# Attention with an expert layer: parts of q and k stored once and replicated on loading, values 72 wide, the last chain in two parts

### Which function is being tuned?

```python
x = L0_attn_x
xn = layernorm(x)
q, k, v = (xn @ Wqkv + bqkv) split by 3, heads of 8
scores = q @ k.T / sqrt(8) - slope[h] * abs(pos_q - pos_k)
s = softmax(scores) @ v, heads joined, @ Wout + bout
xn2 = layernorm(xn) * gamma + beta
w, idx = top_k(softmax(xn2 @ gate_w), 2), w normalized
g = silu(sum over the two experts of w * (gelu(xn2 @ w1 + b1) @ w2 + b2) + xn)
out = x + s * g
```

### What does the change do?

Each of the three parts of q and k is stored once, in an order of (group, parity, dimension, pair) that the weights' permuted columns produce; a feature load writes runs of 3, 2 and 1 part rows, eighteen loads a group in place of six. Values take 72 columns per key tile in place of 96. The remainder of q and k after the first part is taken by VectorE straight from PSUM, ScalarE rounds the second part, and ScalarE normalizes batch 3. Half of `diag`, `wout`, `bout` and `b2`, loaded among the first constants before, are loaded after the first maxima. The last output, with its projection, runs as two halves, and the term with `bout` is added into the residual ahead of it. The layout of `qf` is changed from (pair, variant) to (variant, pair). The diff, cut to its core:

```diff
+QUERY_RUNS = ((0, 3), (3, 2), (5, 1))
-FEATURE_LOADS = 6
+FEATURE_LOADS = 18
-VG = 96
+VG = GH * VH
+SPARE = 32 - VW
...
-        q_dram = nc.dram_tensor("q_dram", (B, NH, HD, len(QK_PARTS), L), BF16, kind="Internal").ap()
-        k_dram = nc.dram_tensor("k_dram", (B, NH, HD, len(QK_PARTS), L), BF16, kind="Internal").ap()
+        q_dram = nc.dram_tensor("q_dram", (B, 3, HG, 2, HD, 2, L), BF16, kind="Internal").ap()
+        k_dram = nc.dram_tensor("k_dram", (B, 3, HG, 2, HD, 2, L), BF16, kind="Internal").ap()
-        vg = sb("vg", [P, HG, KT * VG])
+        vg = sb("vg", [P, HG, KT * VG + SPARE])
...
-                             (earlier_sb[:], earlier), (count_sb[:], counting), (wout_sb[:], Wout),
-                             (bout_bc[:], bout.partition_broadcast(P)),
-                             (b2_bc[:], b2.rearrange("e d -> (e d)").partition_broadcast(P))):
+                             (earlier_sb[:], earlier), (count_sb[:], counting)):
                 sp.dma_start(dst, src).then_inc(late_in, 16)
             load_bias_rows(slice(0, 2), late_in)
             sp.dma_start(ahead_sb[:], ahead).then_inc(late_in, 16)
-            sp.dma_start(diag[:], slope_diag).then_inc(late_in, 16)
+            sp.dma_start(diag[:, 0:NH // 4], slope_diag[:, 0:NH // 4]).then_inc(late_in, 16)
 
             def load_features(b, hg):
 
                 for half in range(2):
-                    rows = slice(64 * half, 64 * half + QK_ROWS)
-
-                    def of(dram):
-                        heads = dram[bass.ds(b, 1), hg * GH:(hg + 1) * GH]
-                        return heads.rearrange("o (s e) d n q -> e (d n) (o s) q", e=2)[half]
-                    for v in (AFTER, BEFORE):
-                        sp.dma_start(qf[rows, hg, :, v], of(q_dram)).then_inc(feat_in[hg], 16)
-                    sp.dma_start(kf[rows, hg], of(k_dram)).then_inc(feat_in[hg], 16)
+                    for first, count in QUERY_RUNS:
+                        rows = slice(64 * half + first * HD, 64 * half + (first + count) * HD)
+                        part = QK_PARTS[first][0]
+                        q = q_dram[bass.ds(b, 1), part, hg, half].rearrange("o d s q -> o d (s q)").broadcast_to([count, HD, 2 * L])
+                        k = k_dram[bass.ds(b, 1), 0:count, hg, half].rearrange("o n d s q -> (o n) d (s q)")
+                        for v in (AFTER, BEFORE):
+                            sp.dma_start(qf[rows, hg, v].rearrange("r s q -> r (s q)"), q).then_inc(feat_in[hg], 16)
+                        sp.dma_start(kf[rows, hg].rearrange("r s q -> r (s q)"), k).then_inc(feat_in[hg], 16)
...
-            for b in range(B):
-                k_first = a_place["k", b, 1] + 1
-                for s, n, done, count in ((0, 0, a_read, k_first), (1, 2, a_read, k_first),
-                                          (0, 1, mid_ready, 2 * b + 1), (1, 1, mid_ready, 2 * b + 2),
-                                          (0, 2, q_split, b + 1), (1, 0, k_split, b + 1)):
-                    sp.wait_ge(done, count)
-                    rows = [i for i, part in enumerate(QK_PARTS) if part[0] == n]
-                    src = parts[b][1][:, 0:len(rows)] if s else parts[b][0][:, n:n + 1].broadcast_to([P, len(rows), L])
-                    sp.dma_start((q_dram, k_dram)[s][b, :, :, rows[0]:rows[-1] + 1].rearrange("h d n q -> (h d) n q"),
-                                 src).then_inc(proj_stored[b], 16)
-                if b == 0:
-                    sp.wait_ge(proj_stored[0], 16 * STORES)
-                    for hg in range(2):
-                        load_features(0, hg)
-                    sp.wait_ge(v_stored[0], 16)
-                    for hg in range(2):
-                        load_values(0, hg)
-            for b in range(B):
-                sp.wait_ge(proj_stored[b], 16 * STORES)
-                sp.wait_ge(v_stored[b % VT], 16 * (b // VT + 1))
...
-                    sp.dma_start(qf[row:row + 3, hg, :, :, qh * HALF:(qh + 1) * HALF],
-                                 max_dram[qh, half].unsqueeze(2).broadcast_to([3, 2, 2, HALF])
-                                 ).then_inc(max_in[(2 * hg + qh) % 4], 16)
+                    for v in (AFTER, BEFORE):
+                        sp.dma_start(qf[row:row + 3, hg, v, :, qh * HALF:(qh + 1) * HALF],
+                                     max_dram[qh, half]).then_inc(max_in[(2 * hg + qh) % 4], 16)
+
+            def store_parts(b):
+
+                k_first = 4 * (b + 1)
+                for s, n, done, count in ((0, 0, first_ready, k_first), (1, 0, first_ready, k_first),
+                                          (0, 1, mid_ready, 2 * b + 1), (1, 1, mid_ready, 2 * b + 2),
+                                          (0, 2, q_split, b + 1), (1, 2, k_split, b + 1)):
+                    sp.wait_ge(done, count)
+                    sp.dma_start((q_dram, k_dram)[s][b, n].rearrange("g e d s q -> (g e d s) q"),
+                                 parts[b][s][:, n]).then_inc(proj_stored[b], 16)
+
+            store_parts(0)
+            sp.wait_ge(proj_stored[0], 16 * STORES)
+            for hg in range(2):
+                load_features(0, hg)
+            sp.wait_ge(v_stored[0], 16)
+            for hg in range(2):
+                load_values(0, hg)
+            for b in range(1, B):
+                store_parts(b)
+            load_maxima(0, 0, 0)
+            for b in range(1, B):
+                sp.wait_ge(proj_stored[b], 16 * STORES)
+            for tile in range(VT):
+                sp.wait_ge(v_stored[tile], 16 * (B // VT))
+            load_bias_rows(slice(2, 4), rows_in)
+            for dst, src in ((diag[:, NH // 4:], slope_diag[:, NH // 4:]), (wout_sb[:], Wout),
+                             (bout_bc[:], bout.partition_broadcast(P)),
+                             (b2_bc[:], b2.rearrange("e d -> (e d)").partition_broadcast(P))):
+                sp.dma_start(dst, src).then_inc(rows_in, 16)
+            load_features(0, 2)
+            load_values(0, 2)
...
+            act.wait_ge(early_in, 16 * EARLY_LOADS)
+            for e in range(2):
+                for s in range(2):
+                    i = nc.scalar.activation(by_row(bias_rows[rows:rows + 2], e, s), by_head(bias_in[rows:rows + 2], e, s), ACT.Identity)
+            i.then_inc(bias_permuted, 1)
+            for n, scale in ((0, HD ** -0.5), (1, 1.0)):
+                for e in range(2):
+                    for s in range(2):
+                        i = nc.scalar.activation(by_row(wqk_sb[:, n], e, s), by_head(wqkv_sb[:, n * D:(n + 1) * D], e, s),
+                                                 ACT.Identity, scale=scale)
+            i.then_inc(weights_permuted, 1)
+
+            def norm_apply(b):
+
+                act.wait_ge(shift_ready, 1 if b == 0 else 2)
+                for t, x_tile in enumerate(norm_tiles(xn, b)):
+                    last = nc.scalar.activation(x_tile, x_tile, ACT.Identity, bias=shift[:, b, t:t + 1], scale=rstd[:, b, t:t + 1])
+                last.then_inc(xn_ready[b], 1)
+
+            def middle_parts(b):
+
+                for s in range(2):
+                    act.wait_ge(rest_ready, 4 * b + 3 + s)
+                    nc.scalar.activation(parts[b][s][:, 1], qk32[:, b % 2, s], ACT.Identity).then_inc(mid_ready, 1)
...
-                    if b >= 2 and c == 0:
-                        act.wait_ge((q_split, k_split)[s], b - 1)
-                    nc.scalar.activation(qk32[:, b % 2, s, cols], src, ACT.Identity, bias=bias, scale=scale)
-                    nc.scalar.activation(parts[b][s][:, 0, cols], src, ACT.Identity, bias=bias, scale=scale).then_inc(a_read, 1)
+                    bias = (bq_scaled[:, 0:1], bias_cols[:, rows + 1:rows + 2])[s]
+                    nc.scalar.activation(parts[b][s][:, 0, cols], src, ACT.Identity, bias=bias).then_inc(first_ready, 1)
+            middle_parts(B - 1)
...
+            act.wait_ge(p_free, ALL_SLOTS + 2)
+            for part in range(END_PARTS):
+                nc.scalar.activation(o_sb[:, end_cols(part)], ps[:, O_BANK, end_cols(part)],
+                                     ACT.Identity).then_inc(end_copied, 1)
...
-            def split(b):
-
-                for s in range(2):
-                    dve.wait_ge(a_read, a_place["qk"[s], b, 1] + 1)
-                    x = qk32[:, b % 2, s]
-                    nc.vector.tensor_tensor(x, x, parts[b][s][:, 0], ALU.subtract).then_inc(rest_ready, 1)
-                for s in range(2):
-                    dve.wait_ge(rest_ready, 2 * b + 1 + s)
-                    nc.vector.tensor_copy(parts[b][s][:, 1], qk32[:, b % 2, s]).then_inc(mid_ready, 1)
+            def norm_shift(i):
+
+                dve.wait_ge(rstd_ready, i + 1)
+                nc.vector.scalar_tensor_tensor(out=shift[:, i], in0=moments[:, i, :, 0], scalar=-1.0, in1=rstd[:, i],
+                                               op0=ALU.mult, op1=ALU.mult).then_inc(shift_ready, 1)
+
+            def rests(b):
+
```

(181 more changed lines are left out.)

5 lines of the change are left out of this document (1 added, 4 removed).

### Where does the old version spend its time?

How to read it: one execution, slowest core, us unless ns; L and a number is a source line. 1 busy time by engine, 2 the same in 40 slices (tenths; PEclk the granted TensorE clock), 3 DMA queues, 4 the chain that set the end, 5 groups by cost and what they waited for, 6 DMA issues and landing times.

```text
span 933.1 us, 28140 instructions
## 1 busy us (share of the span) xinstructions
PE 871.8 (93%) x11264; PEld 499.4 (54%) x11265; DVE 787.8 (84%) x1149; ACT 683.6 (73%) x1421; POOL 248.2 (27%) x256
## 2 busy tenths in 40 slices
PE   4866999998999999999999999899999999999996
PEld 2523444443454444445444444499999944444453
DVE  7988999997999999999999999844444499998773
ACT  4700888785888888888888888855555588877873
POOL 5771000002777200000000000022222267777300
PEclk9955999998999999999999999999999999998998
DMA  9997803037825032130303123022222151111051
GB/s 206 295 383 287 131 22 71 3 71 270 221 77 124 24 73 40 34 72 4 70 5 72 31 44 70 22 67 66 65 66 65 52 116 35 33 40 48 4 141 43
DMA packets 55471, 83.08 MB, mean 89 GB/s; under 512 B 9665, under 2 KB 32742, under 8 KB 55254
## 3 DMA queue, kind: packets, MB, share of 16 engines
q1 hardware_dynamic: 45192, 52.96, 24.0%
q0 software_dynamic: 9680, 28.26, 9.2%
q10 hardware_dynamic: 490, 0.29, 0.1%
HBM read 46.55 MB, written 34.93 MB: 87 GB/s over the span
## 4 chain that ended last, share of the span: by engine, by line
PE 74%; DVE 15%; DMA 4%; SPq 3%; issue 2%; POOL 1%; ACT 1%; DVEq 0%; ACTq 0%
PE ps L1199 26%; PE ps L1150 17%; DVE row_max L926 9%; PE ps L1128 9%; PE ps L1290 7%; PE ps L1299 7%; PE ps L1113 5%; SPq L466 3%; DVE w_sb L794 1%; DMA k_dram<-attn 1%; DMA qf<-max_dram 1%; DMA max_dram<-max_rows 1%; PE ps L1219 1%; PE ps L1283 1%; PE ps L1174 1%
## 5 line engine op out<-in xcount | busy, mean ns | idle before, releaser
L673 ACT ACTIVATE work<-ps 128x512 f32<-128x512 f32 x1024 | 555.3, 595 | 124.0 <-PE ps L1113 81.0
L926 DVE TENSOR_REDUCE row_max<-ps 128x1 f32<-128x1024 f32 x512 | 612.9, 1220 | 33.3 <-PE ps L1113 23.7
L1128 PE MATMUL ps<-kf,qf 60*128 60x512 bf16 (+4 forms) x1536 | 345.3, 321 | 16.4 <-DVE attn L785 8.2
L1150 PE MATMUL ps<-qf,kf 63*128 63x512 bf16 (+4 forms) x1536 | 338.5, 311 | 9.7 <-DMA qf<-max_dram 9.2
L1199 PE MATMUL ps<-work,vg 128*32 128x256 f32 x4096 | 330.0, 394 | 3.9 <-issue 3.4
L1150 PEld LDWEIGHTS ps<-qf,kf 63*128 63x128 bf16 x1536 | 92.0, 94 | 218.6 <-ACT work L673 178.6
L1113 PE MATMUL ps<-ahead_sb,diag 64*128 64x64 f16 x2560 | 194.2, 191 | 0.0
L1113 PEld LDWEIGHTS ps<-ahead_sb,diag 64*128 64x128 f16 x2560 | 160.3, 96 | 47.5 <-issue 3.9
L601 POOL DMA_DIRECT2D slot_y<-slot_out x71 | 38.4, 541 | 399.0 <-DVE slot_out L1039 398.8
L1128 PEld LDWEIGHTS ps<-kf,qf 60*128 60x128 bf16 x1536 | 106.5, 95 | 51.1 <-DVE row_max L926 22.8
L718 ACT ACTIVATE work<-ps,bias_cols 128x128 f32<-128x128 f32 x284 | 81.2, 368 | 61.9 <-PE ps L1290 61.9
(11 more groups left out here) (155 smaller groups left out, 469.2 us busy)
## 6 DMA issues: line engine op xcount, KB each, us to landing
qf<-q_dram SPq DMA_DIRECT2D x64, 192.0 KB, 5.2
kf<-k_dram SPq DMA_DIRECT2D x32, 192.0 KB, 6.0
vg<-v_dram SPq DMA_DIRECT2D x16, 384.0 KB, 7.4
slot_x<-picked POOLq DMA_DIRECT2D x1, 4608.0 KB, 15.3
slot_in<-slot_x SPq DMA_DIRECT2D x71, 64.0 KB, 1.8
slot_y<-slot_out POOLq DMA_DIRECT2D x71, 64.0 KB, 1.8
xn<-in_L_attn_x SPq DMA_DIRECT2D x8, 512.0 KB, 6.5
w_sb<-in_L_ffn_w POOLq DMA_DIRECT2D x2, 2048.0 KB
```

What stands on the lines that cost most here:

```text
L673: nc.scalar.activation(probs[:, slot % 2, h], ps[:, t % T_BANKS, :], ACT.Exp).then_inc(exp_done, 1)
L926: reduce(row_max[:, r % 2, h, qt % QT:qt % QT + 1], ps[:, pair(u):pair(u) + 2, :].rearrange("p b q -> p (b q)"), AX.X, ALU.max).then_inc(s ...
L1128: i = mm(bank[:, a - first:z - first], q[:, BEFORE if past else AFTER, :], kf[rows, hg, h // 2, a:z], start=n == 0, stop=n == len(parts_of ...
L1150: i = mm(bank[:, a - first:z - first], keys, qf[rows, hg, h // 2, AFTER if past else BEFORE, a:z], start=n == 0, stop=n == len(parts_of) - ...
```

### What were the times without the change?

| | us |
|---|---|
| median of three runs | 934.25 |
| profiled execution | 934.83 |
| its span on the core | 933.1 |
| TensorE busy | 871.8 (93%) |
| VectorE busy | 787.8 (84%) |
| ScalarE busy | 683.6 (73%) |
| GpSimd busy | 248.2 (27%) |

### What was predicted before the run?

The prediction took TensorE and VectorE to bound the kernel in turn once attention runs. The maxima's wait (4.2 us), earlier first scores (about 6) and a shorter tail (2.7) made about 13 us, giving 921 us, range 913 to 930.

### What happened to the run time?

The kernel now needs 10.3% more time.

The changed kernel took 1031.67 us (median of 4 runs, 1027.55 to 1032.96), beside 933.94 us before: a ratio of 1.103, with an interval of 1.099 to 1.108. It is 98 us slower.

What follows compares the result with a forecast made beforehand.

Steps and rivals of the forecast that it cites:

- The steady stage should stay as it is: Steady stage, between start and tail: no change in time expected.
- The maxima's wait of 4.2 us goes: Start, after thirteen slots: TensorE's wait for the first maxima, behind the last store of k, disappears, saving 4.2 us.
- First scores 6 us earlier: Start of attention: first scores begin about 6 us earlier, since values and splits end earlier.
- The tail, 2.7 us less: Last output's serial chain, 923.25 to 930.42 us: two overlapped halves without the bias take 4.5 us, 2.7 us less.
- The rival that I named: Start: issuing thirty-six feature loads, 15 us instead of 8, delays first scores; near 940 us; chance of slower 0.03.

Runs made afterwards that it cites:

- one part a load: The changed kernel with each feature load bringing one part of 8 rows, 36 loads a group in place of 18: 991.41 us, ratio 1.058 to before.

### Why was the prediction wrong?

The forecast was 921 us; the kernel took 1031.67 us.

**The main cause.** Twelve of a group's eighteen new feature loads have 3 or 2 copies (for k, parts) as the outermost dimension on their DRAM side, and so keep only a few DMA engines busy. In the changed kernel a stretch with loads still queued shows 0.12 of sixteen engines busy at 48 GB/s; before, a stretch of such loads shows 1.00 at 174 GB/s. The 12 KB store of the maxima on the same queue waits behind such loads: in a steady group 42 of its 48 pieces moved at once and the other six, the share of two engines in sixteen, about 7 us later, so that it took 9.1 us to land. TensorE waited 75.7 us in all for the maxima, against 9.2 us before. With nothing but the order of two dimensions turned round, so that the 8 rows are outermost and the copies inside, the kernel took 931.26 us: the same 18 loads, bytes and repeated DRAM rows, and 100 us less. In the kernel before, splitting each load of 48 rows into 34 and 14 made it 1046 us, and into 32 and 16 only 935.7 us.

The Trainium skill, page "DMA: Bandwidth & Descriptors", section on why a DMA increments its semaphore by 16, states the rule: the descriptor generator "picks the largest k ≤ 16 that divides both of those dim sizes", those of the two sides' slowest dimensions, and the core's lowest-numbered k engines take the load. By that rule a load of 24 rows from 3 copies runs on 3 engines, 16 rows from 2 on 2, and 34 rows on 2. As an estimate by that page, each of the first two engines gets (8 + 8 + 1) x 6 = 102 of a group's 288 rows. The traces agree: 1.9 engines are busy while the queue drains, six pieces of the store are late, and there is a sharp step between 32 and 34 rows.

**"The steady stage should stay as it is": this step failed.** The forecast let no more than the start and the tail change. I judged the loads by their bytes, which did not grow, and by their number, and never by how each is laid over the engines. The steady groups paid for it: the 161st to the 193rd `row_max` took 40.8 us before, from 278.5 to 319.3 us, and 49.6 us in the changed kernel, from 311.1 to 360.7 us.

**The maxima's wait of 4.2 us goes.** TensorE's wait for the first maxima was to vanish. At the first slot it nearly did: 1.3 us is left in the changed kernel between 0 and 110 us. But it came back in the following rounds, 15 times and 74.4 us. That the store of the maxima is sensitive to what stands ahead of it on the queue was in the very rows I read, where it came behind a store of k that took 12.6 us; I used them for the first round only.

**First scores 6 us earlier.** In the changed kernel the first `row_max` started 8.1 us later, at 62.2 for 54.1 us, since TensorE waited 15.3 us for the first features. With the dimensions turned round it started at 48.9 us, 5.2 us earlier and with 2.0 us of that wait left, so the work removed was sized about right. With storing and loading put back as before it started at 54.7 us: the freed work alone gave nothing, because VectorE waited 5.1 us for the values' store. With the dimensions turned round, and so with the smaller stores of q and k, that wait is absent.

**The tail, 2.7 us less.** The time from the first copy of the last output to the end fell from 9.9 to 7.7 us, so 2.1 us before rounding: right in kind and nearly in size.

**The rival that I named** had the issue of the first thirty-six feature loads, 15 us instead of 8, delaying the first scores, with 940 us. The direction was right and the price was not: even with the dimensions turned round these loads held the queue for 27 us, from 30.0 to 57.3 us. The rival let the issue act at the start alone, and it named the issue. Issue does cost: thirty small loads a group, added to the six loads of the kernel before, made 26 us. But in the changed kernel's own 18 loads it is not what decides, as those 18 issue just as long with the dimensions turned round.

**Where the gains went when the loads are mended.** With the dimensions turned round, the 33rd maximum began at 91.12 us and before at 101.56 us, 10.4 us earlier, near the 4.2 + 6 us that the forecast had for the start. The next 32 maxima gave 6.9 us of it back, with 49.5 for 42.6 us: the store of the second maxima, issued behind the later constants and the third group's loads, took 7.5 us to land:

```profile
95.66 7.50 DMA max_dram<-max_rows
103.18 0.78 SPq L496
...
105.50 2.02 DMA qf<-max_dram
```

A further 2.8 us went in the stretch with the expert layer (188.2 for 185.4 us from the first to the last of its 32 maxima), for which no run gives a cause. So constants that are moved behind one wait are put in front of the next; how much of the 7.5 us is theirs and how much the loads' was not separated. With the loads of the kernel before behind the same constants that store took 4.8 us.

### What carries over to other kernels?

Read a DMA by the outermost dimension of both of its sides, not by its bytes: put the rows outermost and the copies of a broadcast inside, and choose row counts with a large divisor up to sixteen, as 48, 32 and 16 rows have here and 34 have not. When a profile shows waits on a small transfer while the DMA share is low, look at what was issued ahead of it on its queue and at how many engines that kept busy. A saving in bytes that comes with more loads also has to be priced in issue time on the queue which carries the small transfers that an engine waits for.

### What did the runs show of the hardware that was not expected?

- Idle DMA engines do not help a queue whose loads are narrow: with 0.12 of sixteen engines busy between 143 and 149 us, the 12 KB store of maxima issued at 143.94 us needed 5.2 us, and 9.1 us in a later group.
- Eight-row loads stayed slow on more engines: 0.53 of sixteen moved 66 GB/s, where the change's loads with the copies inside moved 91 GB/s at 0.29 and the old loads 174 GB/s at 1.00. As an estimate from these figures, the time of a 4 KB row is then 0.53 x 16 x 4096 B / 66 GB/s = 526 ns, against 164 ns by the same sum at 0.12 and 48 GB/s; the single transfers in these two windows average 482 and 160 ns. What the rows wait for was not tried.
- A load's issue took 0.28 us for 8 rows of k and 0.73 us for 24; 48 rows of two pieces each took 0.38 us in the kernel before.
- The mean granted clock goes down as the waits for the maxima go up: 0.971 with 13.8 us of waits (dimensions turned round), 0.957 with 31.8 us (thirty small loads added), 0.941 with 55.5 us (one part a load) and 0.923 with 75.7 us in the changed kernel, where TensorE was busy 23.4 us longer than before for the same instructions.
